# Node-table stores moved from GpSimd to the sync engine, with the first record loads between them

### What does this kernel compute?

```python
feat_src = (layernorm(x) @ W_n).reshape(N, H, D)          # N 6250, H 8, D 32
el = jnp.einsum('nhd,hdt->nht', feat_src, attn_l)
er = jnp.einsum('nhd,hdt->nht', feat_src, attn_r)
em = jnp.einsum('ef,hft->eht', edge_attr_16, attn_m)
e = (einsum('eht,et->eh', el[src], edge_attr_4) + einsum('eht,et->eh', er[dst], edge_attr_4)
     + einsum('eht,et->eh', em, edge_attr_4)) / 3.0
e = jnp.where(e > 0, e, 0.2 * e)
e_exp = jnp.exp(e - segment_max(e, dst)[dst])
a = e_exp / segment_sum(e_exp, dst)[dst]
x = x + segment_sum(feat_src[src] * a[:, :, None], dst).reshape(N, H * D)
x = x + moe(layernorm(x))                                  # router, top 2 of 8 experts, silu(h1) * h3, w2
```

### What does the change do?

The 49 table stores are issued by the sync engine. Its other work of the first stage is put behind certain blocks: the pad records behind block 4, the store of the first packed records behind block 11, the block list behind 22 and 25, and the 16 record loads of the first batch one by one behind blocks 28 to 43. The first batch's targets come behind the last table store, and the second batch's record loads behind those. The first batch's preparation on VectorE, TensorE and ScalarE stands three blocks later (44, not 41). GpSimd keeps one gather, the clearing of `acc` and the wait for all stores.

```diff
--- before.py
+++ after.py
@@ -94,7 +94,8 @@
 CLEAR_AT = 31
 CLEAR = 3
 CLEARS = -(-(BLOCKS + 1) // CLEAR)
-PREP_AT = 41
+PREP_AT = 44
+RECORDS_AT = 28
 
 assert (CHUNKS - 1) * CHUNK + CHUNK_LAST * CW == EDGES
 assert BLOCKS % BC == 0 and TILES % BC == 0
@@ -428,12 +429,16 @@
         with nc.Block() as block:
             @block.sync
             def _(sp):
+                def load_record(batch, w, u):
+
+                    k0 = sp.value_load(start_i[0:1, ds(batch * NI + u, 1)], min_val=0, max_val=EDGES)
+                    sp.dma_start(of_item(rec[w], u).rearrange("p j c -> p (j c)"),
+                                 rec_d[ds(k0, ITEM), :].rearrange("(p j) c -> p (j c)", j=G)).then_inc(rec_in[w], 16)
+
                 def load_records(batch, w):
 
                     for u in range(NI):
-                        k0 = sp.value_load(start_i[0:1, ds(batch * NI + u, 1)], min_val=0, max_val=EDGES)
-                        sp.dma_start(of_item(rec[w], u).rearrange("p j c -> p (j c)"),
-                                     rec_d[ds(k0, ITEM), :].rearrange("(p j) c -> p (j c)", j=G)).then_inc(rec_in[w], 16)
+                        load_record(batch, w, u)
 
                 def records(i, w):
 
@@ -507,21 +512,32 @@
                 for g in range(2, GROUPS):
                     load_x(g)
                 sp.dma_start(rt_rows, router_w).then_inc(rt_in, 16)
-                sp.wait_ge(pad_ok, 3)
-                sp.dma_start(rec_d[EDGES:EDGES + PAD, :].rearrange("(a n) c -> a n c", a=64), pad_rec).then_inc(pads, 16)
-                sp.wait_ge(st_packed, 1)
-                sp.wait_ge(st_pen, 1)
-                sp.dma_start(rec_d[0:FIRST * CHUNK, :].rearrange("(c p t) r -> p c (t r)", p=P, c=FIRST),
-                             rec_st.rearrange("p (c n) -> p c n", c=FIRST)).then_inc(st_out, 16)
-                sp.wait_ge(blk_got, 2)
-                sp.dma_start(blk_d.unsqueeze(0), blk_f).then_inc(blk_out, 16)
-                sp.wait_ge(blk_out, 16)
-                sp.dma_start(base[:, :], blk_d.partition_broadcast(P)).then_inc(base_in, 16)
-                sp.wait_ge(items_ok, 1)
-                sp.wait_ge(st_out, 16)
-                sp.wait_ge(pads, 16)
-                load_records(0, 0)
-                all_slots(slot)
+                for b in range(BLOCKS):
+                    sp.wait_ge(f_sb, b + 1)
+                    sp.dma_start(table[b * P:(b + 1) * P, :], fo[:, b % AHEAD, 0:FD]).then_inc(f_out[b % AHEAD], 16)
+                    if b == 4:
+                        sp.wait_ge(pad_ok, 3)
+                        sp.dma_start(rec_d[EDGES:EDGES + PAD, :].rearrange("(a n) c -> a n c", a=64), pad_rec).then_inc(pads, 16)
+                    if b == 11:
+                        sp.wait_ge(st_packed, 1)
+                        sp.wait_ge(st_pen, 1)
+                        sp.dma_start(rec_d[0:FIRST * CHUNK, :].rearrange("(c p t) r -> p c (t r)", p=P, c=FIRST),
+                                     rec_st.rearrange("p (c n) -> p c n", c=FIRST)).then_inc(st_out, 16)
+                    if b == 22:
+                        sp.wait_ge(blk_got, 2)
+                        sp.dma_start(blk_d.unsqueeze(0), blk_f).then_inc(blk_out, 16)
+                    if b == 25:
+                        sp.wait_ge(blk_out, 16)
+                        sp.dma_start(base[:, :], blk_d.partition_broadcast(P)).then_inc(base_in, 16)
+                    if b == RECORDS_AT:
+                        sp.wait_ge(items_ok, 1)
+                        sp.wait_ge(st_out, 16)
+                        sp.wait_ge(pads, 16)
+                    if RECORDS_AT <= b < RECORDS_AT + NI:
+                        load_record(0, 0, b - RECORDS_AT)
+                targets(-1, 0)
+                records(-1, 0)
+                all_slots(slot, -1)
                 sp.wait_ge(rec_in[0], 16 * NI * (BATCHES // 2))
 
                 sp.wait_ge(chunk_out, 16 * (CHUNKS - FIRST))
@@ -582,8 +598,6 @@
                         pool.wait_ge(bound_row_ok, 1)
                         pool.indirect_dma_start(dst_rows[0:BOUNDS, :], None, dst.rearrange("(r t) -> r t", t=COLS),
                                                 bass.IndirectOffsetOnAxis(ap=row_i[0:BOUNDS, 0:1], axis=0)).then_inc(dst_rows_in, 16)
-                    pool.wait_ge(f_sb, b + 1)
-                    pool.dma_start(table[b * P:(b + 1) * P, :], fo[:, b % AHEAD, 0:FD]).then_inc(f_out[b % AHEAD], 16)
                     if b == CLEAR_AT:
                         pool.wait_ge(items_ok, 1)
                         pool.wait_ge(st_out, 16)
```

### What did one profiled run look like?

The page is one execution under the profiler, slowest core; times in us unless marked ns, Lnnn a source line. Parts: engine busy times, 40 slices in busy tenths (PEclk is TensorE's granted clock), DMA queues, the critical chain, the costliest instruction groups (busy, mean ns, idle before and its releaser), DMA issues. The chain is left out here.

```text
span 3235.0 us, 62571 instructions
## 1 busy us (share of the span) xinstructions
PE 2689.9 (83%) x14878; PEld 2315.0 (72%) x14879; DVE 1844.3 (57%) x5140; ACT 1631.1 (50%) x3857; POOL 1891.2 (58%) x1967
## 2 busy tenths in 40 slices
PE   7679888888887988887888877776439999999998
PEld 5567666676666766666666666664439999999998
DVE  6267777777776767777777777768821111111111
ACT  4366666666666766666666666653312222222222
POOL 3777777777777777777777777771741211212121
PEclk9678888888888788888888888887559999999999
DMA  6676766767766676666666655543646666676764
GB/s 209 194 204 185 204 190 198 203 186 203 202 187 202 187 203 195 168 167 167 167 169 167 166 153 149 144 130 128 210 165 223 220 221 222 216 226 216 225 214 144
DMA packets 355872, 608.91 MB, mean 188 GB/s; under 512 B 183851, under 2 KB 256800, under 8 KB 342150
## 3 DMA queue, kind: packets, MB, share of 16 engines
q0 software_dynamic: 102144, 285.90, 33.6%
q1 hardware_dynamic: 226726, 279.72, 26.1%
q10 hardware_dynamic: 26720, 40.20, 3.8%
HBM read 525.68 MB, written 80.89 MB: 188 GB/s over the span
## 5 line engine op out<-in xcount | busy, mean ns | idle before, releaser
L541 POOL DMA_INDIRECT rows<-table,idx x1664 | 1577.5, 948 | 512.2 <-issue 441.4
L647 PE MATMUL ps_acc<-rows,hot 128*128 128x264 f32 x3328 | 1118.3, 467 | 60.3 <-ACT hot L878 33.9
L647 PEld LDWEIGHTS ps_acc<-rows,hot 128*128 128x128 f32 x3328 | 679.7, 226 | 159.9 <-issue 67.5
L632 PEld LDWEIGHTS ps_term<-er,hot_t 128*128 128x128 f32 x3328 | 578.5, 228 | 256.6 <-issue 196.7
L632 PE MATMUL ps_term<-er,hot_t 128*128 x3328 | 543.7, 292 | 128.6 <-ACT hot_t L862 90.8
L873 ACT ACTIVATE hot<-iota_row,neg_rel 128x128 f32<-128x128 f32 x1664 | 547.6, 390 | 45.2 <-issue 25.7
L1118 DVE TENSOR_TENSOR rows<-rows,ps_p 128x512 f32<-128x512 f32 x832 | 566.3, 681 | 5.6 <-ACT ps_p L884 0.5
L1692 POOL DMA_INDIRECT out_dram<-acc,to x105 | 162.1, 1543 | 674.0 <-ACT acc L1707 338.6
L1768 PE MATMUL ps_h<-acc,w 128*128 128x128 f32 x4200 | 505.6, 276 | 4.3 <-DMA w<-w_t 4.3
L1768 PEld LDWEIGHTS ps_h<-acc,w 128*128 128x128 f32 x4200 | 496.3, 193 | 10.1 <-DMA w<-w_t 4.7
L1132 DVE TENSOR_TENSOR acc<-acc,ps_acc 128x264 f32 x832 | 355.4, 427 | 244.4 <-issue 114.5
(11 more groups left out here) (284 smaller groups left out, 2636.4 us busy)
## 6 DMA issues: line engine op xcount, KB each, us to landing
w<-w_t SPq DMA_DIRECT2D x105, 1408.0 KB, 6.2
rows<-table,idx POOLq DMA_INDIRECT x1664
dst_row<-rel_d SPq DMA_DIRECT2D x52, 512.0 KB, 4.4
rec<-rec_d SPq DMA_DIRECT2D x832, 24.0 KB
rec_d<-pk_out SPq DMA_DIRECT2D x43, 384.0 KB
acc<-slots_x SPq DMA_DIRECT2D x105, 130.0 KB, 4.5
pk_e<-in_edge_attr_dram SPq DMA_DIRECT2D x43, 256.0 KB
w_raw<-in_L_ffn_w_dram ACTq DMA_DIRECT2D x16, 640.0 KB
```

The lines of the kernel that those rows point to most:

```text
L541: pool.indirect_dma_start(rows[:, in_ring(k) + j, :], None, table, bass.IndirectOffsetOnAxis(ap=idx[w][:, t:t + 1], axis=0)).then_inc(gath ...
L632: last = pe.matmul(ps_term[s % 2][:, t * HT:(t + 1) * HT], hot_t[s % 2][:, t, :], flat(er[:, ds(b, 1), :]), start=False, stop=(t == QT - 1))
L647: last = pe.matmul(ps_acc[(k1 - 1) % SUM_BANKS][:, 0:PW], hot[m // QI % 2][:, m % QI * G + j, :], rows[:, in_ring(i * (2 * NI) + at) + j, ...
```

### What were the times without the change?

| what | value |
|---|---|
| time, median of 3 | 3231.44 us (3231.44 to 3232.64) |
| the profiled execution | 3236.82 us, span 3235.0 us |
| GpSimd gathers, L541 | x1664, 948 ns each |
| table stores, L586, issued by GpSimd | x49, from 19.5 to 95.2 us |
| time from issue of a table store to its landing | 2.0 / 2.4 / 7.8 us (min / median / max) |
| ScalarE's copies into `fo` that waited for a table store | 10.2 us in all, 6 times |
| busy share PE, DVE, ACT, POOL | 83%, 57%, 50%, 58% |

### What was expected?

Behind the first stage the kernel was taken as bound by GpSimd's row gathers, so the first gather's start sets the end. The terms -4 + 7 + 2 = +5 us gave 3236 us, range 3222 to 3246.

### Faster or slower?

The edit cost 0.66% of the run time.

The changed kernel takes 3253.22 us (median of 6, 3252.66 to 3256.59), the kernel before 3232.18 us in the same comparison (median of 6, 3231.44 to 3233.15): a ratio of 1.0066, 95% interval 1.0055 to 1.0076, or 21 us more. The profiled execution took 3253.21 us, with a span of 3251.4 us. The profiled execution of before was 4.6 us above its median, so that the two spans lie only 16.4 us apart.

The account below looks back on a forecast made before the run.

Parts of the forecast that it names:

- The sum: Forecast's total for the first stage: -4 (last store sooner) + 7 (first stores' delay) + 2 (record loads) = +5 us.
- The start of the first gather sets the end: Edge stage: gathers run nearly back to back, so a shift of the first one's 101.00 us start reaches the end unchanged.
- The first stores wait behind the input loads, the fifth block's copy comes near 33 us, some 7 us of delay: Start of first stage: sync engine's stores issue only from 27.57 us, behind input loads, delaying the fifth block some 7 us.
- The record loads between stores cost 0.3 us a block, 2 us in all: Sixteen blocks with record loads: 1.48 us against TensorE's 1.24 us, about 5 us with gaps, half hidden by the ring.
- The last store comes 3 to 4 us sooner: End of first stage: sync engine issues some 0.8 us sooner, no record loads compete; 3 to 4 us off.
- The targets and the second batch's later records lie off the path: The earlier targets and later second batch were taken to lie off the gathers' path, with no term in the sum.
- The strongest way to the other side: First stage loses only 2 us, gains waits of about 8 us and 4 us: 3221 us; faster by over 0.2%, chance 0.20.
- the ring of output buffers: First stage's four output buffers, already held back by table stores before: the copy at 30.95 us waited 2.32 us.

### Why was the prediction wrong?

The forecast was 3236 us, 5 us slower, in a range of 3222 to 3246 us. The kernel took 3253.22 us, 21 us slower. The main cause: with the table stores on the sync engine, the first stage ends later, and GpSimd's first row gather starts at 121.34 us instead of 101.00. Three things make this delay. The first stores queue behind the input loads: with the stores of the first 8 blocks back on GpSimd the kernel took 8.0 us less than the changed one. GpSimd's clears of `acc` run in an unbroken row that holds up VectorE: with one wait ahead of each clear it took 8.8 us less. The last blocks wait for record loads that are spread between stores: with the stores from block 29 on back on GpSimd, which breaks up the row of clears too, it took 15.2 us less, 6.4 us beyond the paced clears. With the stores at both ends back on GpSimd and the rest of the change kept, the kernel took 3231.93 us, as before. The parts sum to 23.2 us, which is the 21 us within what the runs can tell.

Two steps failed. The sum had nothing for GpSimd's clears, and it had 2 us for the record loads between stores. By the traces the delay of 20.34 us is made of 4.85 us up to block 28, 7.69 us by the clears, 1.33 us of slower pace and 7.43 us in the last three blocks, which wait for the last record load, less 0.96 us at the end.

- **"The start of the first gather sets the end": right.** Over seven kernels the span less the first gather's start was 3129.7 to 3134.0 us. The gathers were nearly back to back, as the forecast had it: behind the first one, none in the kernel before or in the changed one had more than 0.34 us of idle time ahead of it. From the first to the last gather it was 2083.5 us before and 2080.1 us after. The later start did not give these 3.4 us back: a kernel whose first gather began at 99.64 us took 2080.4 us. They are the gathers' own duration, 948 against 946 ns at the mean, in a profiled execution of before that was 4.6 us above its median.
- **"The first stores wait behind the input loads, the fifth block's copy comes near 33 us, some 7 us of delay": right in what waits for what, and in part by luck in the number.** The copy came at 32.84 us, after a wait of 10.08 us. But the first store was not held until 27.57 us, as the forecast assumed: it went out at 25.51 us, against GpSimd's at 19.51, and then took 7.2 us to land, against 5.2 us. So 6.0 of the 8.1 us are the order of issue on the sync engine, and 2.1 us the longer landing. With the first 8 stores back on GpSimd the copy came at 24.92 us, the 28th block 7.0 us earlier, and the kernel took 3245.27 us. The Trainium skill, "DMA: Bandwidth & Descriptors", section "Queues, rings and completion order", says that on each DMA engine the descriptors of one queue row are consumed in ring order, and that an engine takes turns between rows. By that rule a store behind input loads in the sync engine's row waits for them, and one in GpSimd's row takes turns with them; the landing of 7.2 us against 5.2 us agrees.
- **"The record loads between stores cost 0.3 us a block, 2 us in all": the step that was mis-sized.** The pace was near the forecast (1.58 us against 1.30 us a block), and ScalarE's waits for it only added 1.33 us by block 46. What the sum left out is who waits for the sixteenth load. It was issued at 106.86 us, the preparation of the first batch began at 108.73 us, and TensorE and ScalarE have that preparation in their programs ahead of the last three blocks. The copies of blocks 46 and 47 lay 7.72 us apart, and 1.09 us before. With the stores from block 29 on back on GpSimd the 16 loads were out at 92.5 us, the two copies lay 1.41 us apart, and the time fell by 6.4 us beyond what paced clears gave. The sum priced the pace alone, and put the wait for the last load at nothing without a reason.
- **"The last store comes 3 to 4 us sooner": wrong in size.** From the last copy to the first gather it was 7.11 us before and 6.15 us after, 0.96 us less. The store did go out 0.8 us sooner behind its copy. But it took 4.8 us to land with no record load beside it, and 4.9 us before with them, so their absence was worth next to nothing. In both kernels ScalarE issues two weight loads (`w_raw`) just ahead of this store, at 115.20 and 115.62 us (93.89 and 94.31 before), and the last store issued ahead of these loads landed in 1.8 us (2.1 before). That these loads hold up the last store is likely and was not tested.
- **What the prediction didn't have at all: GpSimd's clears.** The stores on GpSimd had spaced the 17 clears of `acc`, one every 1.3 us. Without them the clears ran from 68.05 to 80.06 us in a row, one begun every 0.72 us and 0.75 us long at the median, so that there was no gap. In that row VectorE's `tensor_scalar` of 128x7 numbers took 5.51 us, to the end of the row, and the copy of the next block came 7.69 us late. Alone it takes 0.17 us, and between the spaced clears of the kernel before it took 1.08 us. One wait ahead of each clear took the gap away: 0.17 and 0.59 us, and 3244.4 us for the kernel. The Trainium skill, "SBUF — State Buffer", section "SBUF: two separate sides", says that VectorE and GpSimd share a pair of ports under an exclusive lock, which goes for a whole instruction to whichever starts first, and which a VectorE instruction in a two-port mode needs. By that rule a single-input `tensor_scalar` is held and a `tensor_tensor` isn't held by a clear, which reads nothing; the trace agrees, with `tensor_tensor` at 0.17 us amid the row. On the length it differs: the `tensor_scalar` was held for 5.51 us and not for one clear of 0.75 us, and the measurement decides.
- **"The targets and the second batch's later records lie off the path": right.** The kernel before with that order alone took 3232.73 us, a ratio of 1.0002 (0.9993 to 1.0012), and in the changed kernel, where these records come later still, no gather but the first waited longer than before.
- **The strongest way to the other side, in which the stalls of the ring of output buffers vanish with GpSimd's queue and the kernel takes 3221 us, did not come.** ScalarE's waits for a store rose from 10.2 to 14.2 us. A grain of it is true: with the first 8 stores on GpSimd block 28 came 2.1 us earlier than before the change.

### What carries over to other kernels?

When work is taken from an engine, ask what it held apart: here the issues of the stores had spaced the clears, and freed of them GpSimd held up VectorE for 5.5 us in one piece. When an engine's queue gets more to do, price not only its pace but who waits for its last item, and what stands behind that wait in the waiting engines' programs. A store moved to another queue takes its place behind all that this queue already has to do, however cheap its issue is.

### What did the runs show that was not expected?

- A row of GpSimd memsets without a gap can keep a VectorE instruction out for many of them, not for one: 5.51 us, the time of more than seven clears, up to the end of the row. With the first 8 stores back on GpSimd, where the row of clears is there too, it was 5.51 us again, to the end. But this is no rule for every instruction: the two norms that met the start of the same row were let through inside it, after 3.03 and 0.92 us, and why is open. Beside clears that come one a block the `tensor_scalar` took 0.59 us, less than one clear. The clears of the changed kernel, as the view of their line has them:

```profile
L609 POOL MEMSET acc<- x17: 531/751/897, 68.0 to 79.5; 128x792 f32 x16, 128x528 f32 x1
```

- Which VectorE instructions are held showed in one stretch: seven `bn_stats` took 2.37 us in all beside the clears, as elsewhere (2.38 us), three `tensor_tensor` 0.17 us each, and two norms (`tensor_scalar`, 0.41 us each alone) 3.87 us together. The `scalar_tensor_tensor` behind the held `tensor_scalar` shows 5.43 us, but it stood behind it on the same engine, so that this says nothing of its own.
- The issue of a table store takes 0.43 us at the median on the sync engine and 0.54 us on GpSimd, and it lands 1.9 and 2.4 us after issue. These gains were worth nothing that the time shows: with 20 of the 49 stores on the sync engine the ratio to before was 0.9998.
